# Fetching one gather tile in 96 row by row on SyncE, with addresses from registers

### What does this kernel compute?

```python
def _L0_gnn_ref(h, edge_index, edge_sh, edge_radial, ...):
    src, dst = (edge_index[0], edge_index[1])
    x = jax.nn.silu(edge_radial @ W1 + b1)
    x = jax.nn.silu(x @ W2 + b2)
    tpw = x @ W3 + b3                       # 256 weights per edge: W00, W110, W01, W10
    hs = h[:, :MUL]
    hv = h[:, MUL:].reshape(-1, MUL, 3)
    hs_e = hs[src]
    hv_e = hv[src]
    m0 = ALPHA * (einsum('eu,euw->ew', hs_e * sh0[:, None], W00) + INV_SQRT3 * einsum('eui,ei,euw->ew', hv_e, sh1, W110))
    m1 = ALPHA * (einsum('eu,ei,euw->ewi', hs_e, sh1, W01) + einsum('eui,euw->ewi', hv_e * sh0[:, None, None], W10))
    agg = segment_sum(messages, dst) / np.sqrt(AVG_NEI)
    return h_self + agg

h = jnp.maximum(_layernorm(x), 0.0)
x = x + _L0_gnn_ref(h, edge_index, edge_attr_4, edge_attr_8, ...)
h = jnp.maximum(_layernorm(x), 0.0)
x = x + segment_sum(h[src], dst) / jnp.maximum(deg, 1.0)[:, None]
```

### What was edited?

Of every twelve groups, the last tile of one (the fourth group, then each twelfth after it, beginning with group 15: eight tiles in all) is not gathered by GpSimd. SP loads the 128 source nodes of that tile, twelve at a time in eleven of the twelve groups, into registers, issues one DMA of 128 bytes for each row into a tile of its own, `row_tile`, and copies that tile into its place in `h_src` with one more DMA when the slot is free. ScalarE and VectorE wait for that copy as well in slot 3. The loops are rearranged for it: SP and GpSimd have bodies of twelve groups, and the other three engines have an outer loop of cycles round an inner loop of three times four groups. The list of those source nodes is laid out on the host as `row_src`.

```diff
--- before.py
+++ after.py
@@ -50,13 +50,16 @@
 LOW = 2048.0
 EARLY = 19
 EPS = 1e-5
+CYCLE = 12
+CYCLES = (GROUPS - 5) // CYCLE
+ROWS_AT_ONCE = 12
 
 C_MSG = (2.0 * MUL) ** -0.5 / 16.0 ** 0.5
 C_VEC = C_MSG / 3.0 ** 0.5
 C_SELF = MUL ** -0.5
 
 
-def build(nc, x, src, dst, first, pair_first, sh, rad, w1, w2, w3, bias12, b3, wself, ident, spread, out):
+def build(nc, x, src, dst, first, pair_first, row_src, sh, rad, w1, w2, w3, bias12, b3, wself, ident, spread, out):
     h_table = nc.dram_tensor("h_table", (COLS, F), F32, kind="Internal").ap()
     msg_table = nc.dram_tensor("msg_table", (GROUPS, P, TG * F), F32, kind="Internal").ap()
     ctx = ExitStack()
@@ -82,6 +85,7 @@
         rad_sb = packed[32:32 + 2 * NB, 0:2048].rearrange("p (s n) -> p s n", s=4)
         w1_sb = packed[32:32 + 2 * NB, 2048:2048 + P]
         first_sb = packed[64:65, 0:TILES // 2].bitcast(I32)
+        row_sb = packed[96:97, 0:CYCLES * P].bitcast(I32)
         lane_table = sb("lane_table", [P, TILES, 2], FP16)
         key_table = sb("key_table", [P, TILES, 2], FP16)
         place_table = sb("place_table", [P, 1, TILES], FP16)
@@ -117,6 +121,7 @@
         vec_terms = terms[:, :, SCA:].rearrange("p t (i n) -> p t i n", i=3)
         t01 = sb("t01", [P, TH, MUL], F32)
         agg_sb = sb("agg_sb", [P, F], F32)
+        row_tile = sb("row_tile", [P, F], F32)
         shared = sb("shared", [P, 4, BLOCKS, 1], FP16)
         ident_w = sb("ident_w", [P, WG], F32)
 
@@ -165,6 +170,10 @@
         b3_step = sem("b3_step")
         b3_rows_landed = sem("b3_rows_landed")
         h_stored = sem("h_stored")
+        row_list_landed = sem("row_list_landed")
+        rows_fetched = sem("rows_fetched")
+        row_tile_copied = sem("row_tile_copied")
+        row_tiles_ready = sem("row_tiles_ready")
         h_turned = sem("h_turned")
         h_t_copied = sem("h_t_copied")
         self_ready = sem("self_ready")
@@ -236,14 +245,20 @@
         H_STEP = 13
         HALF_STEPS = 14
 
+        row_tiles = [0, 1]
+
         def every_group(eng, step):
 
             step(0, 0, 1, True, False)
-            rounds = (GROUPS - 2) // 4
-            with eng.Fori(0, rounds) as i:
-                for k in range(1, 5):
-                    step(4 * i + k, k % 4, i + 1 + k // 4, False, False)
-            for g in range(4 * rounds + 1, GROUPS):
+            inner = CYCLE // 4
+            with eng.Fori(0, CYCLES) as i:
+                row_tiles[0] = i
+                with eng.Fori(0, inner) as j:
+                    row_tiles[1] = j + 1
+                    for k in range(1, 5):
+                        step(CYCLE * i + 4 * j + k, k % 4, inner * i + j + 1 + k // 4, False, False)
+            row_tiles[:] = CYCLES, 1
+            for g in range(CYCLE * CYCLES + 1, GROUPS):
                 step(g, g % 4, g // 4 + 1, False, g == GROUPS - 1)
 
         def bases_of(engine, pair, n):
@@ -252,8 +267,10 @@
                 first_sb[0:1, bass.ds(pair, n)], engines=[engine], min_val=0, max_val=N,
                 skip_runtime_bounds_check_because="destinations are node numbers, and the padding's is N")[1]
 
-        def landed(g, use):
-
+        def landed(g, slot, use):
+
+            if slot == 3:
+                return 16 * (TG * CYCLE // 4 - 1) * row_tiles[0] + 16 * TG * row_tiles[1]
             filled = isinstance(g, int) and g == GROUPS - 1
             return 16 * TG * use - (16 * EMPTY if filled else 0)
 
@@ -304,6 +321,7 @@
                 sp.dma_start(to, fr).then_inc(weights_landed, 16)
             sp.dma_start(b3_f[:, 0, :], b3).then_inc(weights_landed, 16)
             sp.dma_start(first_sb, pair_first).then_inc(weights_landed, 16)
+            sp.dma_start(row_sb, row_src).then_inc(row_list_landed, 16)
             sp.dma_start(src_all, src).then_inc(edges_landed, 16)
             sp.dma_start(dst_all, dst).then_inc(edges_landed, 16)
             sp.dma_start(first_bc, first.partition_broadcast(P)).then_inc(edges_landed, 16)
@@ -317,15 +335,30 @@
                 for j in range(3):
                     sp.dma_start(b3_rows[64 * half + j:64 * half + j + 1, :], b3_parts[:, j, :]).then_inc(b3_rows_landed, 16)
 
-            def loads(g, slot, use, first_step, last):
-                load(g + 4, slot, True)
-            loads(0, 0, 1, True, False)
-            rounds = (GROUPS - 6) // 4
-            with sp.Fori(0, rounds) as i:
-                for k in range(1, 5):
-                    loads(4 * i + k, k % 4, i + 1, False, False)
-            for g in range(4 * rounds + 1, GROUPS - 4):
-                loads(g, g % 4, 1, False, True)
+            sp.sem_inc(row_tiles_ready, 1)
+            sp.wait_ge(row_list_landed, 16)
+            sp.wait_ge(h_stored, 16)
+
+            def fetch_rows(cycle, start, end):
+
+                nodes_of = nc.values_load_multi_w_load_instructions(
+                    row_sb[0:1, bass.ds(cycle * P + start, end - start)], engines=[mybir.EngineType.SP], min_val=0,
+                    max_val=N - 1, skip_runtime_bounds_check_because="sources are node numbers")[1]
+                for k, node in enumerate(nodes_of):
+                    sp.dma_start(row_tile[start + k:start + k + 1, :], h_table[bass.ds(node, 1), :]).then_inc(rows_fetched, 16)
+
+            load(4, 0, True)
+            with sp.Fori(0, CYCLES) as i:
+                for k in range(1, CYCLE):
+                    load(CYCLE * i + k + 4, k % 4, True)
+                    fetch_rows(i, (k - 1) * ROWS_AT_ONCE, min(k * ROWS_AT_ONCE, P))
+                target = CYCLE * i + CYCLE + 3
+                load(target + 1, 0, True)
+                sp.wait_ge(hv_sh1_ready, target - 3)
+                sp.wait_ge(rows_fetched, 16 * P * i + 16 * P)
+                sp.dma_start(h_src[:, 3, TG - 1, :], row_tile[:, :]).then_inc(row_tile_copied, 16)
+                sp.wait_ge(row_tile_copied, 16 * i + 16)
+                sp.sem_inc(row_tiles_ready, 1)
             with sp.If(general(sp)):
                 sp.wait_ge(messages_stored, 16 * GROUPS)
                 sp.wait_ge(ones_ready, 1)
@@ -371,7 +404,15 @@
                     pool.wait_ge(scaled_ready, g - 3)
                 gather(slot, use, TG - EMPTY if last else TG)
 
-            fetch_groups(pool, fetch_sources)
+            for g in range(4):
+                fetch_sources(g, g, 1, True, False)
+            with pool.Fori(0, CYCLES) as i:
+                for k in range(4, CYCLE + 4):
+                    pool.wait_ge(hv_sh1_ready, CYCLE * i + k - 3)
+                    pool.wait_ge(scaled_ready, CYCLE * i + k - 3)
+                    gather(k % 4, 3 * i + k // 4 + 1, TG - 1 if k == CYCLE + 3 else TG)
+            for g in range(CYCLES * CYCLE + 4, GROUPS):
+                fetch_sources(g, g % 4, g // 4 + 1, False, g == GROUPS - 1)
             with pool.If(general(pool)):
                 nc.gpsimd.iota(iota_all, pattern=[[1, ACOLS]], base=0, channel_multiplier=0,
                                allow_small_or_imprecise_dtypes=True).then_inc(iota_all_ready, 1)
@@ -619,7 +660,9 @@
 
             def copy_scalars(g, slot, use, first_step):
 
-                act.wait_ge(sources_landed[slot], landed(g, use))
+                act.wait_ge(sources_landed[slot], landed(g, slot, use))
+                if slot == 3:
+                    act.wait_ge(row_tiles_ready, row_tiles[0] + 1)
                 if not first_step:
                     act.wait_ge(products_ready, 2 * g - 1)
                 nc.scalar.copy(lhs_s[:, slot % 2, :, 2, :], h_src[:, slot, :, 0:MUL]).then_inc(scalars_copied, 1)
@@ -809,7 +852,9 @@
 
             def vector_times_direction(g, slot, use, first_step):
 
-                dve.wait_ge(sources_landed[slot], landed(g, use))
+                dve.wait_ge(sources_landed[slot], landed(g, slot, use))
+                if slot == 3:
+                    dve.wait_ge(row_tiles_ready, row_tiles[0] + 1)
                 dve.wait_ge(sh_landed[slot], 16 * use)
                 if not first_step:
                     dve.wait_ge(dots_ready, g)
@@ -1086,7 +1131,9 @@
     spread[F, 2 * F] = 1
     arrays = {
         "x": np.asarray(x), "src": src_p, "dst": dst_p, "first": np.ascontiguousarray(dst_p[0:1, :]),
-        "pair_first": np.ascontiguousarray(dst_p[0:1, 0::2]), "sh": sh_p, "rad": rad_p,
+        "pair_first": np.ascontiguousarray(dst_p[0:1, 0::2]),
+        "row_src": np.ascontiguousarray(src_p[:, CYCLE * TG + 4 * TG - 1::CYCLE * TG][:, :CYCLES].T.reshape(1, -1)),
+        "sh": sh_p, "rad": rad_p,
         "w1": w1, "w2": w2, "w3": w3, "bias12": b12, "b3": in_order(np.asarray(L0_gnn_b3).reshape(1, NTP)), "wself": wself,
         "ident": np.eye(P, dtype=f32), "spread": spread,
     }
```

### Where does the old version spend its time?

The page is one execution under the profiler, slowest core; times in us unless marked ns, Lnnn a source line. Parts: engine busy times, 40 slices in busy tenths (PEclk is TensorE's granted clock), DMA queues, the critical chain, the costliest instruction groups (busy, mean ns, idle before and its releaser), DMA issues.

```text
span 1104.6 us, 26821 instructions
## 1 busy us (share of the span) xinstructions
PE 918.8 (83%) x5791; PEld 417.9 (38%) x5791; DVE 961.8 (87%) x2538; ACT 737.6 (67%) x3059; POOL 786.8 (71%) x813
## 2 busy tenths in 40 slices
PE   5888888888788888888888888888888888888858
PEld 2333333333343333333333333333333333333338
DVE  7888998898898898889889888988898888898964
ACT  4576677667667766766776776677667667667740
POOL 2777777777777777777777777777777777777700
PEclk9999999999999999999999999999999999999988
DMA  4111111111111111111111111111111111111001
GB/s 95 16 20 20 17 19 18 18 17 19 18 17 19 19 18 18 19 19 16 19 19 17 18 19 19 17 18 19 18 18 19 18 17 19 18 17 19 16 4 19
DMA packets 69132, 21.74 MB, mean 20 GB/s; under 512 B 53806, under 2 KB 67104, under 8 KB 69104
## 3 DMA queue, kind: packets, MB, share of 16 engines
q0 software_dynamic: 25792, 13.26, 8.1%
q1 hardware_dynamic: 43312, 8.15, 4.1%
HBM read 20.52 MB, written 0.81 MB: 19 GB/s over the span
## 4 chain that ended last, share of the span: by engine, by line
POOL 66%; issue 25%; PE 3%; DVE 2%; DMA 1%; POOLq 1%; ACT 1%; DVEq 0%; SPq 0%; ACTq 0%
POOL h_src L364 66%; PE ps L549 2%; DMA h_table<-counts 0%; PE ps L470 0%; DMA h_src<-h_table,idx_sb 0%; DMA counts<-x 0%; POOLq L362 0%; ACT lhs L628 0%; PE ps L447 0%; POOLq L370 0%; POOLq L361 0%; POOLq L274 0%; ACT hot L611 0%; DVE hot L804 0%; DMA idx_sb<-src 0%
## 5 line engine op out<-in xcount | busy, mean ns | idle before, releaser
L364 POOL DMA_INDIRECT h_src<-h_table,idx_sb x806 | 785.9, 975 | 263.2 <-issue 241.4
L470 PE MATMUL ps<-work,hot 128*40 128x280 f32 x1616 | 244.7, 425 | 2.0 <-ACT hot L618 0.6
L447 PE MATMUL ps<-w_sb,y 64*128 64x256 f32 x1616 | 218.6, 392 | 0.0
L460 PE MATMUL ps<-hot 128*128 128x300 f16 x808 | 156.1, 295 | 70.6 <-ACT shared L640 69.2
L611 ACT ACTIVATE hot<-iota_w,cur 128x40 f32<-128x40 f32 x808 | 200.1, 329 | 0.0
L839 DVE TENSOR_TENSOR work<-ps,lhs 128x768 f32<-128x768 f32 x202 | 192.8, 955 | 0.9 <-PE ps L447 0.9
L846 DVE TENSOR_TENSOR work<-ps,lhs 128x768 f32<-128x768 f32 x202 | 191.6, 949 | 0.0
L628 ACT ACTIVATE lhs<-h_src,sh_sb 128x32 f32<-128x32 f32 x808 | 181.9, 307 | 0.0
L582 ACT ACTIVATE y<-ps,b_sb 128x256 f32<-128x256 f32 x202 | 84.8, 471 | 121.5 <-PE ps L403 121.5
L447 PEld LDWEIGHTS ps<-w_sb,y 64*128 64x128 f32 x1616 | 158.8, 194 | 16.7
L637 ACT CAST counts<-ps 128x275 f32 x404 | 161.2, 399 | 4.9 <-PE ps L460 3.4
(11 more groups left out here) (109 smaller groups left out, 809.6 us busy)
## 6 DMA issues: line engine op xcount, KB each, us to landing
h_src<-h_table,idx_sb POOLq DMA_INDIRECT x806
packed<-rad SPq DMA_DIRECT2D x101, 32.0 KB, 1.7
idx_sb<-src SPq DMA_DIRECT2D x101, 4.0 KB, 1.7
sh_sb<-sh SPq DMA_DIRECT2D x101, 16.0 KB
counts<-src SPq DMA_DIRECT2D x1, 404.0 KB, 3.3
counts<-dst SPq DMA_DIRECT2D x1, 404.0 KB, 4.3
counts<-first SPq DMA_DIRECT2D x1, 404.0 KB, 5.6
h_table<-counts SPq DMA_DIRECT2D x1, 400.0 KB, 5.5
```

The costliest lines, as they stand in the source:

```text
L364: nc.gpsimd.indirect_dma_start(h_src[:, slot, t, :], None, h_table, bass.IndirectOffsetOnAxis(ap=idx_sb[:, slot, t:t + 1], axis=0)).then_i ...
L447: m = nc.tensor.matmul(tpw_ps[:, half, t * NTP:(t + 1) * NTP], y2[q, slot % 2, edges:edges + P], w3_sb[q, :], start=False, stop=(k == 1))
L460: m = nc.tensor.matmul(cnt_ps[:, pair % 2, :], oh_a[:, half, t % TH, :], oh_k[:, half, t % TH, :], start=(t % 2 == 0), stop=(t % 2 == 1))
L470: m = nc.tensor.matmul(agg_ps[t % 2 * UPPER:t % 2 * UPPER + WG, :], oh_w[:, t, :], terms[:, t, :], start=(t < 2), stop=(t >= TG - 2))
```

### What were the times without the change?

| | |
|---|---|
| time, median of 3 | 1103.38 us |
| the profiled execution | 1106.38 us, span 1104.6 us |
| granted TensorE clock, mean | 0.968 |
| GpSimd busy | 786.8 us (71%) x813 |
| VectorE busy | 961.8 us (87%) x2538 |
| ScalarE busy | 737.6 us (67%) x3059 |
| TensorE busy | 918.8 us (83%) x5791 |
| DMA, mean | 20 GB/s |

### What was expected?

The prediction took GpSimd's gathers to bound the kernel, with VectorE the next limit: 1103.4 us less 10.2 us for eight gathers plus 3 us of register arithmetic gave 1096 us, 8 times in 10 between 1091 and 1120 us.

### Faster or slower?

Change in run time: +0.77%.

| | before | after |
|---|---|---|
| time, median of 8 | 1102.91 us | 1111.78 us |
| lowest to highest | 1101.62 to 1108.56 us | 1109.29 to 1114.03 us |
| ratio (95% interval) | | 1.0077 (1.0063 to 1.0092) |
| profiled execution, span | 1106.38 us, 1104.6 us | 1109.86 us, 1108.0 us |

The change makes the kernel 0.8% slower, some 9 us.

The account below looks back on a forecast made before the run.

Parts of the forecast that it names:

- GpSimd is the bound, and a gather less is 1.275 us less: GpSimd's gathers, 91% of the span, pace everything; eight fewer at 1.275 us each take 10.2 us off.
- VectorE has 0.1 us a group to give: VectorE, next limit: its 0.80 us issue gap against a mean of 0.91 us leaves 10 us in all.
- The nested loop eats some 3 us of the gain: VectorE's gap: register arithmetic of the nested loop and the slot 3 waits together cost some 3 us.
- The waits of slot 3 add register arithmetic: VectorE's gap: these waits add register arithmetic, counted with the nested loop in the same 3 us.
- SP keeps up: SP's row transfers, loads and copy take 104 us of the 123 us of twelve groups, so indices come early enough.
- The strong rival: SP at 1.0 us a row makes GpSimd wait for indices: 1300 us; any slowdown over 0.5% had 0.28.
- The milder rival: Two-variable loop arithmetic of 0.2 us a group on VectorE or ScalarE: 1113 us; any slowdown over 0.5% had 0.28.
- the likeliest case: Whole kernel: faster by over 0.5%, chance 0.5, with 1096 us predicted.

### Why the prediction of 1096 us was wrong

The forecast was a gain of 7 us, since GpSimd, put at 91% of the chain of waits, loses eight gathers of 1.275 us. The kernel became 9 us slower, 1111.8 us. **The main cause is the loop in a loop in VectorE's own queue: it makes VectorE's step 0.09 us longer on average, and VectorE had no slack to hide it in.** The nested loop alone, with no work moved, gave 1110.8 us (ratio 1.0062, 1.0038 to 1.0086); on VectorE alone, together with the new waits, it gave 1110.1 us. About two thirds of the added time stand where the loops go back, beside register arithmetic; the cause of the rest is open.

- **"GpSimd is the bound, and a gather less is 1.275 us less": wrong, and the main miss.** Two engines were tied, and the chain of waits can go through either: with the nested loop and the new waits on VectorE alone the kernel took 1110.1 us, and its chain was still 63% GpSimd. With 192 of the 806 gathers left out instead of eight, the time fell by 0.39% (interval 0.21 to 0.58%), 4.7 us; had the gathers set the pace with 10 us of slack behind them, it would have fallen by 10 us. So eight gathers could never bring 10.2 us. In the change itself their relief reached ScalarE, whose waits for gathers fell from 171.4 to 18.2 us, and went no further. The sign was in the profile: VectorE's steps stood 10.15 us apart on average (40.6 us for four) with no wait in them, and GpSimd's eight gathers took 10.2.
- **"VectorE has 0.1 us a group to give": wrong.** I took the shortest gap ahead of its step (0.80 us) from the mean (0.91 us) and called the difference slack. The mean is that of three steps with 0.81 us and one with 1.30 us, where the loop of four steps goes back: (3 x 0.81 + 1.30) / 4 = 0.93 us. None of it is a wait for gathers. With a quarter of the gathers left out the gaps stayed at 0.81 and 1.30 us.
- **"The nested loop eats some 3 us of the gain": right place, the term sized at a third.** It measured 1.10 us in twelve steps, 8.8 us in all. The gap where the loop goes back grew from 1.30 to 1.43 us, and to 1.75 us where the outer loop goes back as well; the rest, about 0.14 us in one step of four, lies inside the step, ahead of a multiplication and beside no register instruction. What the loop line adds to VectorE's queue shows the first part. Before, and after (times in ns, min/median/max):

```profile
L243 DVEq FUSED_REGOPS  x24: 98/98/104, 44.4 to 984.3; - x24
L243 DVEq COMPARE_BRANCH  x24: 50/56/78, 86.4 to 1024.6; - x24
```

```profile
L256 DVEq FUSED_REGOPS  x24: 217/217/217, 47.6 to 990.0; - x24
L256 DVEq COMPARE_BRANCH  x24: 50/56/67, 88.4 to 1030.6; - x24
```

  The branch costs the same 56 ns. What grew is the computing of values from two counters at the head of the body, from 98 to 217 ns. Where the outer loop goes back, a second compare and branch of 63 ns and two moves of 43 and 36 ns come on top.
- **"The waits of slot 3 add register arithmetic": not seen in the time.** With the nested loop and no such waits the kernel took 1110.8 us, with both 1111.8 us; the intervals (1.0038 to 1.0086 and 1.0046 to 1.0094) overlap almost wholly.
- **"SP keeps up": right.** A row cost about 0.1 us for its register and 0.4 us for its issue, 0.5 against the 0.64 us that I reckoned, and SP idled 2.6 us before its next load. (By the forecast's own sum 19 of 123 us stayed free, 15%, where it said an eighth.) With SP fetching all these rows beside an unchanged kernel the time was 1103.0 us, ratio 0.9989 (0.997 to 1.0009). The strong rival, that SP delays the indices, did not happen.
- **The milder rival named the right engine and came near the time by luck.** It had loop arithmetic of 0.2 us a group on VectorE or ScalarE, which less the 10.2 us gained by the gathers would give 1113 us. What came was 0.09 us a group on VectorE and no gain to set against it: both terms were too large, and their errors cancelled. The range of 1091 to 1120 us holds the measured time; the direction and the likeliest case do not.

What stays open: what the pause of 0.14 us is, and by which path GpSimd follows VectorE. In the kernel with the nested loop alone its last gather began 4.4 us later than before, while its program had not changed. It waited no longer (263.0 us idle against 263.2), but its gathers took 790.5 us instead of 785.9 us: the delay is in the gathers themselves. A possible reason stands in the last section. Nor was an offload tried that leaves VectorE's loop flat, as the gathers left out in only one group of twelve make the count that VectorE waits for uneven; by the kernel with 192 gathers left out its gain would be at most some 4.7 us.

### What carries over to other kernels?

When one engine fills the chain of waits and another shows no waits at all, compare their periods: where they agree within a per cent, they are tied, and relief of the first is worth only the distance to the second. Ask a change that offloads work what it adds to the instruction stream of every engine that has no idle time, loop counters included. An "issue" gap is slack only if it shrinks when the supplier speeds up; compare it by position in the loop body, not by its mean.

### What did the runs show of the hardware?

- Computing loop values from two counters instead of one took VectorE's queue 204 ns instead of 98 ns at each head of the body with the nested loop alone, and 217 ns with the waits of slot 3 as well. It is in the open, as nothing of VectorE runs beside it there.
- A body of twelve steps instead of four made one branch cost 2.73 us of no work. The whole gap, loads of registers included, was 3.81 us, against 1.30 us before and 1.75 us in the nested loop.
- A gather of GpSimd sometimes lasts 1.35 us instead of 0.94 us. Timelines of before, GpSimd and then VectorE:

```profile
496.24 0.94 POOL L364 DMA_INDIRECT h_src<-h_table,idx_sb  x1 [0.30 <-issue]
497.49 1.35 POOL L364 DMA_INDIRECT h_src<-h_table,idx_sb  x1 [0.30 <-issue]
```

```profile
497.24 0.78 DVE L804 TENSOR_TENSOR hot<-iota_k,key_table 128x1200 f16<-128x1200 f16 x1
497.94 0.95 DVE L839 TENSOR_TENSOR work<-ps,lhs 128x768 f32<-128x768 f32 x1
```

  Before, it happens to gathers that begin within the first half microsecond of VectorE's f16 comparison L804: between 100 and 1000 us these 31 lasted 1.34 us on average, the other 675 lasted 0.95 us. The comparison is not the only such instruction: with two of eight gathers left out, 58 of the 66 gathers over 1.2 us in that stretch began during an f32 sum of two SBUF tiles (L860, `work<-work`), and lasted 1.59 us on average. That would tie GpSimd's pace to VectorE's step. The Trainium skill, page "SBUF — State Buffer", section "Who interferes with whom", says that a VectorE instruction with two SBUF inputs contends with a GpSimd instruction that reads SBUF, and not with one that only writes. The coincidence in the traces fits a contention of this kind, as both VectorE instructions have two SBUF inputs and a gather reads its indices from SBUF. The same section infers that building DMA descriptors needs the write interface, which `tensor_tensor` leaves free; by that the gathers should not have stretched. No run here took the comparison away, so the cause is argued and not shown.
